# A graph network on one core: the first layer's aggregation placed in the building stage, the second edge load on another queue

**Profiler page.** How to read it: one execution, slowest core, us unless ns; L and a number is a source line. 1 busy time by engine, 2 the same in 40 slices (tenths; PEclk the granted TensorE clock), 3 DMA queues, 4 the chain that set the end, 5 groups by cost and what they waited for, 6 DMA issues and landing times.

```text
span 1515.6 us, 21852 instructions
## 1 busy us (share of the span) xinstructions
PE 1196.2 (79%) x8769; PEld 858.7 (57%) x8769; DVE 800.2 (53%) x972; ACT 589.7 (39%) x2248; POOL 158.2 (10%) x163
## 2 busy tenths in 40 slices
PE   0126778776676665777999999999999999999994
PEld 0114555554454443455767666777766666666672
DVE  1679999999999999994334000121100022422233
ACT  0637788887887877663000100000000000003223
POOL 0103132231312313210000000000000000000000
PEclk9997778788887877889999999999999999999997
DMA  5315765655645534347555566547788788754430
GB/s 102 91 43 165 219 238 168 233 213 171 240 161 196 198 129 170 137 175 264 169 173 168 171 192 191 170 149 236 257 294 295 275 289 285 275 170 128 128 112 17
DMA packets 137030, 282.49 MB, mean 186 GB/s; under 512 B 18587, under 2 KB 90000, under 8 KB 130698
## 3 DMA queue, kind: packets, MB, share of 16 engines
q1 hardware_dynamic: 121524, 270.54, 52.7%
q10 hardware_dynamic: 15374, 10.12, 3.1%
HBM read 199.03 MB, written 81.60 MB: 185 GB/s over the span
## 4 chain that ended last, share of the span: by engine, by line
PE 51%; DVE 36%; ACT 4%; issue 2%; DMA 1%; POOL 1%; SPq 0%; ACTq 0%; DVEq 0%
PE banks L716 44%; DVE arena L966 8%; DVE arena L964 8%; DVE arena L932 5%; DVE arena L997 4%; DVE arena L928 2%; DVE arena L921 2%; ACT arena L527 1%; PE banks L729 1%; DVE r_t L923 1%; DVE arena L941 1%; DVE r_t L947 1%; PE banks L769 1%; DMA sim_sum<-arena 1%; PE banks L770 1%
## 5 line engine op out<-in xcount | busy, mean ns | idle before, releaser
L716 PE MATMUL banks<-arena 125*128 125x375 bf16 (+3 forms) x3500 | 549.2, 316 | 22.8 <-ACT arena L527 18.3
L716 PEld LDWEIGHTS banks<-arena 125*128 125x128 bf16 (+1 forms) x3500 | 382.7, 110 | 183.5 <-ACT arena L527 26.2
L623 PE MATMUL banks<-arena 128*128 128x375 bf16 x650 | 235.3, 373 | 88.6 <-issue 65.1
L445 ACT CAST arena<-banks 128x750 bf16<-128x750 f32 (+1 forms) x225 | 167.7, 745 | 91.2 <-PE banks L626 88.1
L527 ACT COPY arena<-banks 128x375 f32<-128x375 f32 (+1 forms) x60 | 22.2, 423 | 442.0 <-PE banks L716 442.0
L625 PE MATMUL banks<-arena 128*128 128x125 bf16 x650 | 159.6, 246 | 0.0
L626 PE MATMUL banks<-arena 128*128 128x125 bf16 x650 | 159.4, 245 | 0.0
L966 DVE TENSOR_TENSOR arena<-arena,countsT 128x4992 bf16<-128x4992 bf16 (+2 forms) x50 | 138.0, 2759 | 1.7
L964 DVE TENSOR_TENSOR arena<-iota,countsT 128x4992 bf16<-128x4992 bf16 (+2 forms) x50 | 138.1, 2761 | 1.5 <-PE cnt L630 1.5
L716 PE MATMUL banks<-arena,xa 125*128 125x375 f32 x500 | 133.9, 426 | 4.2 <-ACT arena L527 4.2
L603 PE MATMUL gx<-arena 125*128 125x364 bf16 x425 | 78.2, 340 | 69.7 <-DVE arena L932 69.7
(11 more groups left out here) (198 smaller groups left out, 1502.7 us busy)
## 6 DMA issues: line engine op xcount, KB each, us to landing
arena<-sim_sum SPq DMA_DIRECT2D x50, 1562.5 KB, 6.5
arena<-count_all SPq DMA_DIRECT2D x75, 781.2 KB, 4.4
sim_sum<-arena SPq DMA_DIRECT2D x25, 1562.5 KB, 8.8
arena<-in_edge_attr SPq DMA_DIRECT2D x24, 952.0 KB
count_all<-arena SPq DMA_DIRECT2D x25, 781.2 KB, 3.4
count_ctrl<-arena SPq DMA_DIRECT2D x25, 781.2 KB, 5.1
arena<-count_ctrl SPq DMA_DIRECT2D x25, 781.2 KB, 4.4
countsT<-in_L_gnn_wt_w ACTq DMA_DIRECT2D x16, 512.0 KB, 7.1
```

The lines of the kernel that those rows point to most:

```text
L445: nc.scalar.copy(st_c[b % 2][:, :, lo:hi, :], ps[:, 0:hi - lo, B:3 * B].rearrange("p c (m n) -> p m c n", n=B)).then_inc(S["set_out"], 1)
L623: nc.tensor.matmul(to[:, 0:3 * B].rearrange("p (k n) -> p k n", n=B), hot[:, SRC, i, :], hot[:, HI:CTL + 1, i, 0:B], start=first, stop=Fal ...
L716: last = nc.tensor.matmul(acc[h][:, 0:HALF[h]].rearrange("p (b n) -> p b n", n=B), lhs, piece[:, lo:hi, r, :], start=(s == 0 and p3 == 0), ...
```

**Old kernel.**

| | before |
|---|---|
| time, median of 3 | 1520.38 us (1518.8 to 1520.77) |
| profiled execution, its time | 1517.49 us |
| profiled execution, its span | 1515.6 us |
| PE busy | 1196.2 us (79%) |
| DVE (vector engine) busy | 800.2 us (53%) |
| ACT (ScalarE) busy | 589.7 us (39%) |
| POOL (GpSimd) busy | 158.2 us (10%) |
| mean granted TensorE clock | 0.915 |

**Reference program.**

```python
# x (3125, 128); src, dst (53125,); edge_attr_128 (53125, 128)
# layer 0
agg = segment_sum(x[src], dst)
x = layernorm(x + relu((x + agg) @ new_w.T + lin_b))   # new_w from a GRU step on a memory
# layer 1: msg = where(ty2 == 0, x[src] @ Wd.T + bd, x[src] @ Wc.T + bc)
x = layernorm(x + relu(segment_sum(msg, dst) + x @ Ws.T + bs))
# layer 2, two rounds: x = 0.5 x + 0.5 segment_sum(x[src] * sim(edge_attr)) / deg
# layer 3: a GRU cell on segment_sum(x[src] @ Wmsg.T + bmsg + embed[ty9])
```

**Patch.** Layer 0's pass over the stored counts goes. In its place PE multiplies each block's count matrix, as it lies in SBUF after its eviction, with the features, and adds the block's own features through an identity; this stands after the routing of a chunk and before the table of the next. ScalarE copies the finished block. x is split into its three parts inside the stage, on ScalarE and the vector engine, and x is loaded once more after the stage. Attribute buffers go from three to two, the weight buffer of layer 0 from two halves to one, the eviction from nine sets a block to ten (3 and 2 banks), and the similarities are stored in five pieces a block from seven slots. The second part of the edge lists is issued by SyncE instead of ScalarE.

```diff
-        SETS = 9
+        SETS = 10, FIVES = 5, SLOTS_S = 7
...
     # PE, in the loop over chunks
             route(i)
+            first_layer(i - 3)
             table(i + 1)
...
+            def first_layer(b):
+                pe.wait_ge(S["set_out"], 2 * SETS * (b + 1))
+                if b == 0:
+                    pe.wait_ge(S["x_split"], 1)
+                else:
+                    pe.wait_ge(S["h_out"], b)
+                for s in range(NB):
+                    for p3 in range(3):
+                        nc.tensor.matmul(acc0, xs_a[:, p3, s, :], st_c[b % 2][0:B, COUNT, s, :], start=(s == 0 and p3 == 0), stop=False)
+                for p3 in range(3):
+                    last = nc.tensor.matmul(acc0, xs_a[:, p3, b, :], ident_bf[0:B, 0:B], start=False, stop=(p3 == 2))
+                last.then_inc(S["l0_done"], 1)
...
     # ScalarE, after the first 12 squares of a chunk, ahead of the slot copies (b = i - 1)
+                    if b >= 2:
+                        act.wait_ge(S["l0_done"], b - 1)
+                        nc.scalar.copy(hT[:, (b - 2) * B:(b - 1) * B], acc0).then_inc(S["h_out"], 1)
...
     # ScalarE, eviction of a block
-                evict(i - 3, range(4, SETS))
+                evict(i - 3, range(5, SETS))
+                    if k % 2 == 0 and u >= SLOTS_S:
+                        act.wait_ge(sim_out[u % SLOTS_S], 16 * (u // SLOTS_S))
...
     # ScalarE, before its loop
-            for n, a in enumerate((dst, src, ty2, ty9)):
-                for c, k in PARTS[1]:
-                    act.dma_start(ei[...], edge_dram(a, c, k)).then_inc(S["ld_edges2"], 16)
...
     # SyncE, in the loop over chunks (n = i + 4, b = i - 3)
-                    if n >= 3:
-                        sp.wait_ge(S["dots_done"], 2 * (n - 2))
+                    if n >= 2:
+                        sp.wait_ge(S["dots_done"], 2 * (n - 1))
                     (two loads of the chunk's attributes, into attr_buf[n % 2] instead of [n % 3])
-                if n == 8:
+                if n == 1:
                     (load of x)
+                    (the eight loads of the second part of the edge lists)
+                    for k in range(FIVES):
+                        sp.wait_ge(S["set_out"], 2 * (SETS * b + 2 * k + 2))
+                        u = b * FIVES + k
+                        sp.dma_start(dense_b[SIM][b][:, k * GW:(k + 1) * GW], st_s[u % SLOTS_S]...).then_inc(sim_out[u % SLOTS_S], 16)
                     (two stores of counts)
-                    sp.dma_start(dense_b[SIM][b], st_s[b % 2]...)
...
     # vector engine
+                if i == 1:
+                    dve.wait_ge(S["xs_hi"], 1)
+                    v.tensor_tensor(x_t, xa[0:B, :, :], xs_a[:, 0, :, :], ALU.subtract).then_inc(S["xs_rest"], 1)
+                    dve.wait_ge(S["xs_mid"], 1)
+                    v.tensor_tensor(xs_a[:, 2, :, :], x_t, xs_a[:, 1, :, :], ALU.subtract).then_inc(S["x_split"], 1)
     (the question's norm is taken up after the first edge fields instead of before them)
...
     # after the stage, PE: the five linear parts of layer 0 in a row, then the passes
+            pe.wait_ge(S["h_out"], NB)
+            for g in range(G):
+                l0_linear(g)
...
     # after the stage, vector engine
+            dve.wait_ge(S["ld_x0"], 16)
             for g in range(G):
-                (wait for the pass's group; hT = agg + xT)
-                relu_add(0, g, xa)
+                relu_add(0, g, xb)
                 layernorm(0, g, xb)
                 split(1, xb, g, sq)
```

More of the change, by code:

```diff
@@ L54 @@
 NT = 14
-SETS = 9
+SETS = 10
+FIVES = 5
+SLOTS_S = 7
 RING = 4
@@ L134, in program @@
         obuf = at(P_OBUF, [GW])
-        attr_buf = [at(A_ATTR + n * JM * D, [JM, D], lanes=B) for n in range(3)]
-        st_s = [at(A_STS + n * NB * B, [NB, B]) for n in range(2)]
+        attr_buf = [at(A_ATTR + n * JM * D, [JM, D], lanes=B) for n in range(2)]
+        st_s = [at(A_STS + n * GB * B, [GB, B]) for n in range(SLOTS_S)]
         st_c = [at(A_STC + n * NB * B, [2, NB, B], BF16) for n in range(2)]
@@ L147, in program @@
         dstf, srcf, t2, t9, db, sbl, do, so, cv, tmp, tm2 = (at(A_OHK + (4 + n) * T, [T], F32, B) for n in range(11))
-        sp_a = at(P_XS1, [GB, D], F32, B)
+        x_t = at(A_OHK + 6400, [NB, D], F32, B)
+        xs_a = at(A_XS, [3, NB, D], BF16, B)
+        hT = xa[:, :, :].rearrange("p b d -> p (b d)")[:, 0:N]
         countsT = sb("countsT", [128, N])
-        fb = countsT[:, 2048:2672].bitcast(BF16).rearrange("p (u n) -> p u n", u=2)
-        featc = countsT[:, 2672:2984].bitcast(BF16).rearrange("p (u s f) -> p u s f", u=2, f=F)
-        wtr = countsT[:, 0:2048].rearrange("p (a n) -> p a n", a=2)
+        fb = countsT[:, 2112:2736].bitcast(BF16).rearrange("p (u n) -> p u n", u=2)
+        featc = countsT[:, 2736:3048].bitcast(BF16).rearrange("p (u s f) -> p u s f", u=2, f=F)
+        wtr = countsT[:, 0:1024]
+        junk = countsT[0:B, 1024:2048 + 64].bitcast(BF16).rearrange("p (j d) -> p j d", d=D)
         kq = sb("kq", [B, T, 4], BF16)
@@ L175, in program @@
         ident = sb("ident", [128, 128])
+        ident_bf = sb("ident_bf", [128, 128], BF16)
+        ones_f = sb("ones_f", [128, B])
         tri = sb("tri", [128, 128])
@@ L194, in program @@
         frow = sb("frow", [B, F])
[L195 to L198, removed]
+        fkey, fdo, fso, fdb, fsbl, fdg, fsk, ft2, ft9, ftmp = (at(2 * 3200 + n * T, [T], F32, B) for n in range(10))
+        kb, same, same_tri = (at(2 * 3200 + 10 * T + n * B, [B], F32, B) for n in range(3))
+        ohoff = at(2 * 3200 + 10 * T + 3 * B, [B], BF16, B)
+        rhs12 = at(2 * 3200 + 10 * T + 4 * B, [NB, F], BF16, B)
         counts = sb("counts", [B, NB, FN])
@@ L248, in program @@
         S = {n: sem(n) for n in names}
-        attr_in = [sem(f"attr_in{k}") for k in range(3)]
+        attr_in = [sem(f"attr_in{k}") for k in range(2)]
+        sim_out = [sem(f"sim_out{k}") for k in range(SLOTS_S)]
         piece_in = [sem(f"piece_in{k}") for k in range(RING)]
@@ L278, in batches @@
             return [range(0, mid), range(mid, NS)]
-        L0, L1A, L1B, L2A, L2B, L3 = range(6)
-        PASSES = [(COUNT, xs3[0]), (COUNT, xs3[1]), (CTRL, xs3[1]), (SIM, xa), (SIM, xb), (COUNT, xs3[0])]
+        L1A, L1B, L2A, L2B, L3 = range(5)
+        PASSES = [(COUNT, xs3[1]), (CTRL, xs3[1]), (SIM, xa), (SIM, xb), (COUNT, xs3[0])]
         FIRST, LAST = -4, NC + 2
@@ L301, in _ @@
                 if n < NC:
-                    if n >= 3:
-                        sp.wait_ge(S["dots_done"], 2 * (n - 2))
+                    if n >= 2:
+                        sp.wait_ge(S["dots_done"], 2 * (n - 1))
                     for lo, hi in ((0, 112), (112, B)):
-                        sp.dma_start(attr_buf[n % 3][lo:hi, 0:JS[n], :], attr_dram(n)[lo:hi]).then_inc(attr_in[n % 3], 16)
-                if n == 8:
+                        sp.dma_start(attr_buf[n % 2][lo:hi, 0:JS[n], :], attr_dram(n)[lo:hi]).then_inc(attr_in[n % 2], 16)
+                if n == 1:
                     sp.dma_start(xa[0:B, :, :], x.rearrange("(b p) d -> p b d", p=B)).then_inc(S["ld_x"], 16)
+                    for k, a in enumerate((dst, src, ty2, ty9)):
+                        for c, w in PARTS[1]:
+                            sp.dma_start(ei[:, k, AT[c]:AT[c + w]].rearrange("p (c j) -> p c j", j=JS[c]), edge_dram(a, c, w)).then_inc(S["ld_edges2"], 16)
                 b = i - 3
@@ L311, in _ @@
                     for k in range(2):
-                        sp.wait_ge(row_out[k], 48 * 3)
-                    for k in range(EARLY):
-                        load(0, 0, k)
+                        sp.wait_ge(row_out[k], 32 * 3)
+                    for k in range(SLOTS_S):
+                        sp.wait_ge(sim_out[k], 16 * (FIVES * NB // SLOTS_S - 1))
                 if 0 <= b < NB:
-                    sp.wait_ge(S["set_out"], 2 * SETS * (b + 1))
+                    for k in range(FIVES):
+                        sp.wait_ge(S["set_out"], 2 * (SETS * b + 2 * k + 2))
+                        u = b * FIVES + k
+                        sp.dma_start(dense_b[SIM][b][:, k * GW:(k + 1) * GW], st_s[u % SLOTS_S][:, :, :].rearrange("p s n -> p (s n)"))\
+                            .then_inc(sim_out[u % SLOTS_S], 16)
                     for m in range(2):
                         sp.dma_start(dense_b[m][b], st_c[b % 2][:, m, :, :].rearrange("p s n -> p (s n)")).then_inc(row_out[b % 2], 16)
-                    sp.dma_start(dense_b[SIM][b], st_s[b % 2][:, :, :].rearrange("p s n -> p (s n)")).then_inc(row_out[b % 2], 16)
+            for k in range(SLOTS_S):
+                sp.wait_ge(sim_out[k], 16 * len(range(k, NB * FIVES, SLOTS_S)))
             for k in range(2):
-                sp.wait_ge(row_out[k], 48 * len(range(k, NB, 2)))
+                sp.wait_ge(row_out[k], 32 * len(range(k, NB, 2)))
             sp.sem_inc(S["built"], 1)
+            sp.wait_ge(S["l0_done"], NB)
```

(113 more changed lines are left out.)

74 lines of the change are left out of this document (37 added, 37 removed).

**Estimate beforehand.** The prediction took the vector engine to pace the building stage and PE to set the end later. Its sum was 1520.4 - 80 - 15 + 10 + 32 = about 1467 us, range 1425 to 1518.

**After the run.** New time over old: 0.9954, so close to no change.

The changed kernel takes 1511.74 us (median of 6; 1510.26 to 1515.84) against 1519.59 us before: a ratio of 0.9954, 95% interval 0.9936 to 0.9972. The profiled execution's span fell from 1515.6 to 1508.4 us. The forecast was 1467 us, with a range that began at 1425 and ended at 1518: the direction came true, about a seventh of the size did.

What follows compares the result with a forecast made beforehand.

Steps and rivals of the forecast that it cites:

- About 80 us fall away: Behind the building stage: the first layer's own pass goes, 84 us sooner less about 5 given back, about 80 us saved.
- The reload of x: After the building stage, before the next pass: x loaded again, put at about 708 us on the old time axis.
- Five layer norms on the vector engine: Before the next pass's first group ends: five norms that no pass covers any more, about 9 us each.
- About 15 us: Start of the stage: SyncE takes ScalarE's edge loads but delays its own attribute loads, so about 15 us are saved.
- About 10 us: Start of the stage: splitting x inside the stage takes back about 10 us of the gain.
- 25 us a chunk, 1.3 more: Building stage's chunks: ScalarE's added waits and evictions make each 25 us, 1.3 more, 25 times, about 32 us added.
- slack of 3.8 us: ScalarE in each chunk of the building stage: 3.8 us of slack, said not to cover all the added work.
- 78 matmuls a block fit into PE's time: Building stage: 78 added matmuls of 125 columns per chunk take about 4.5 us, and PE has that time.

**Why the prediction was right in its direction and wrong in its size.**

The main cause of the measured outcome: the change takes some 72 us away behind the building stage, and makes the stage 65 us longer (its last eviction ended near 686.9 us and now ends near 751.5), most of it (about 45 of the 65) in the loop over chunks, where one new round of waits makes a chunk 25.95 us long instead of 23.66. With that loop opened at two places (the stores issued ahead of the attribute load, ScalarE taking up the finished block after its dot products) the same work took 1468.2 us instead of 1511.7, and a chunk 23.86.

The loop is the largest cost, but the miss of 45 us (1511.7 for 1467) is spread over four terms of the forecast's sum: about 15 at the start, where the forecast had a gain that did not come; about 13 in the loop, whose price was too low; 11 at the end of the stage, for which the sum had no term; and about 8 behind the stage, where less fell away. The terms, and where the 7.2 us of span come from, in the two profiled executions:

| part | forecast, us | measured, us | how it is read |
|---|---|---|---|
| start of the stage | -15 | 0 | second chunk's first ranking operation at 96.92 and 96.90 |
| splitting x in the stage | +10 | +9.4 | third chunk's ranking at 111.78 and 121.13 |
| loop over chunks | +32 | +39, and +6 | 17 x 2.29; and the lag with which the loop begins, at the load that waits for the seventh chunk's dot products, less the split: 190.47 - 175.53 - 9.4 |
| end of the stage | 0 | +11 | lag of the last eviction, 64.6, less the 54 at the last attribute load: 631.66 - 554.04 - 23.66 |
| behind the stage | -80 | -72 | 77.2 to the end of the next pass's first group, 5 given back after it |

- **"About 80 us fall away" with the first layer's own pass.** Right in the main: 72 do. From the last eviction to the end of the next pass's first group it was 840.8 - 686.9 = 153.9 us and is 828.2 - 751.5 = 76.7. The parts were less well seen. The reload of x took 18.19 us of the chain and ended at 776.7 us, about 4 later than forecast once the longer stage is taken off (712 for 708); it would have been more, had the stores ahead of it not landed sooner than before (5.90 us for the last instead of 11.78). Five layer norms on the vector engine, without a pass to cover them, were counted in full; since PE's program puts all five linear parts ahead of the pass, that pass's first group begins after three of them, and its 20.24 us run beside the last two.

- **"About 15 us" at the start.** This step failed: the gain was nothing. The forecast let the vector engine's 36.4 us wait for ScalarE's square root fall away, since SyncE issues the edge loads now, and took back some 21 us (36.4 less the 15 it counted) for the attribute loads that SyncE issues later because of them. That delay took back everything. SyncE issued the edges from 8.94 to 49.35 us, and the third attribute load stands behind them in its program; ScalarE waited 31.57 us for that load, and the vector engine 34.2 us for ScalarE. The two attribute buffers that remain of three did not hold this load up: the dot products of the first chunk, which it waits for since then, had ended by 22.9 us. With the second edge load put back on ScalarE's queue the kernel took 1524.0 us, 12.3 more, so within the changed kernel the move is worth about 12; but that is not the forecast's 15. There ScalarE took 44.1 us to issue the edges, against 33.7 in the kernel before, and routing began 12.2 us later than in the kernel before; 10.4 of these stand already where ScalarE ends its issuing. Why the same loads took longer to issue there was not run. The Trainium skill ("Trainium Kernel Development and Optimization", Key Constraints) says that issuing DMAs from several engines saves only the sequencer's issue time; the trace agrees in so far as the move freed ScalarE's sequencer of three issue groups of 16.15, 8.14 and 9.45 us and SyncE then spent 26.17, 4.74 and 9.42 on the same loads.

- **"About 10 us" for the split of x.** Right: 9.4.

- **"25 us a chunk, 1.3 more".** This step failed, by its size: 17 chunks were 2.29 us longer each. (25 less the 23.57 that the forecast read is 1.43, not 1.3; by that the term would have been 36 us instead of 32.) The forecast had named the mechanism, first layer, slot copies, stores and evictions in a loop, but charged it as ScalarE's work beyond its slack of 3.8 us. The loop isn't a sum of ScalarE's busy times: it holds a DMA landing of 8.18 us, PE's 2.70 us of routing and 4.38 us of first layer, and 3.33 us of dot products, one after the other, and ScalarE waits at two of them (in this round 2.11 us for the store and 2.18 us for the first layer; its busy time fell from 83.90 to 76.03 us in the same 100). The changes to the order alone show it: with ScalarE taking up the finished block after its dot products the kernel took 38.1 us less than the changed kernel, with the stores issued ahead of the attribute load 19.5 less, with both 43.5 less and not 57.6. Two cuts in one loop don't add once the vector engine's own 23.6 us rule.

- **That 78 matmuls a block fit into PE's time.** Right: they take 4.20 + 0.18 us, as forecast (4.5), and with the loop opened at both places a chunk is only 0.2 us longer than before, though they all still run. It was their place in the order of waits that cost.

- **The end of the stage, for which the sum had no term.** It cost 11 us: the last blocks, with nothing left to rank, now carry a first layer each, and the chain of waits has two of them between the last evictions, 4.37 us each. It stands apart from the loop over chunks: with the loop opened at both places the end still cost 11.5 us (the last eviction lagged 25.0 us, the loop had ended with a lag of 13.5). What makes up the rest of the 11 stays open.

**What to carry to other kernels.**

Work that fits into an engine's idle time is free only if nobody waits for it at a point where the loop is already closed; follow a wait around until it comes back to itself, and add up every link, DMA landings among them, instead of asking whether each engine has time. Two cheap moves to try first: issue short stores that free a buffer ahead of a long load on the same queue, and put the wait for a result just before its buffer is needed again. And when issuing moves from one engine to another, look at what the other engine issues next and who waits for that: here a wait of 36.4 us was traded for one of 34.2.

**What the runs showed of the hardware that was not expected.**

- A store of 312.5 KB lands in a median of 7.9 us when it is issued behind a load of 1,062.5 KB on SyncE's queue, in a burst of five, and in 2.2 us when issued ahead of it, one by one as the sets are evicted. The Trainium skill ("DMA: Bandwidth & Descriptors", Queues, rings and completion order) says that on each DMA engine a queue's descriptors are consumed in the order of its ring; the two medians agree with that, though the two orders differ in the burst as well.
- The reload of x moves 1,562.5 KB and took 18.19 us on the chain, in rows of 512 bytes, with loads of counts issued right behind it; a similarity piece of the same size, in rows of 2,500 bytes, is loaded in a median of 6.6 us. Which of the two differences matters was not run.
- While PE waits for the reload of x and then runs only linear parts between norms, the granted clock is low; busy times and the clock of the changed kernel in the second of these stretches and in the first group of the pass:

```profile
777.00:803.60 26.60, 13.59 (x60) 12.80 (x60) 22.17 (x38) 3.10 (x6) 0.00 (x0) 0.56 0.26 88
...
808.00:828.00 20.00, 20.00 (x150) 14.22 (x148) 10.42 (x17) 1.03 (x2) 0.00 (x0) 1.00 0.54 161
```

  In the 25 us before, PE was busy for 8.78 us, at 0.72; then for 13.59 of 26.6 us, at 0.56. 0.56 on average is close to the lower level of 1.2 GHz. Pairs of the linear part's matmuls then take 0.43 us on the chain, against 0.22 before, where the pass kept PE busy around them.
